# Attention: where a step holds no max tile, the values' product is issued in one piece behind the fourth score

## The chip, the cores and the metric

One core of a Trainium2 chip. The metric is the device time of one execution in microseconds; lower is better. Times of a kernel are medians over several executions, and the profile is of one further execution.

## The reference

An adaLN block with batch 1, T = 4096 tokens, D = 256: a causal attention with rotary embedding (16 heads of 16), then a second block that has its own attention (16 query heads, 4 key heads) and a mixture of experts.

```python
x = X                                                   # (1, 4096, 256)
h = layernorm(x) * (1 + ca) + sa
x = x + ga * attn(h)                                    # 16 heads, causal, softmax(q k^T / 4) v
h = layernorm(x) * (1 + cb) + sb
x = x + gb * ffn(h)

def ffn(x):
    x = x + attention(rmsnorm(x, g1))                   # 16 query heads, 4 key/value heads, causal
    return x + moe(rmsnorm(x, g2))                      # 4 experts, top 2
```

Both attentions run through the same function of the kernel, `attention`, called once for each.

## The kernel before

The kernel is a row of stages: projection with rotary embedding, attention, output projection, the same again for the second attention, then dispatch and experts. Each attention works on groups of four heads (GROUP = 4, four groups) and chunks of 512 queries (CHUNK, eight of them), 32 pairs of group and chunk. It has two streams of work:

- **Max tiles** (`max_tile`, L877 on TensorE, L818 on VectorE). Scores with queries on the partitions, 128 x 512, only to find each query's maximum: one matmul (L884), one reduction by VectorE (L822, L825). When a chunk's tiles are through, its maxima are turned by TensorE (`turn_rows`, L937), copied (L839, L841) and laid as two extra rows under the queries by DMA.
- **Units** (chunk n, key block b of 128 keys). `score` (L887) forms keys x queries for head h, one matmul of up to 512 queries (L899), two heads to a pair of PSUM banks `sT[p]`; the maximum is subtracted by the extra rows. On the four diagonal blocks (b < 4) only the queries from offset `off` on (384, 256, 128, 0) are computed, and two small matmuls (L904) add the mask. ScalarE takes one exp for each pair of heads (`exps`, L799) into `prob[:, u % 2]`, which has two places. `values` (L908) adds V^T x prob into `o_acc`, one matmul per head (L920), each head in its own strip of 32 output partitions. In the trace each of these float32 matmuls is two instructions.

`values` splits the 512 columns into halves. Its first piece waits for both exps of its unit, its last one raises `pv_done`, for which the exp two units on waits (L798), as `prob` has two places. When a chunk's last product is done, ScalarE copies `o_acc` to `o_sb` (L807), TensorE turns it (`turn_o`, L930), and VectorE divides by the sums (L852, L855).

The order on TensorE is fixed ahead in `steps_in_order` and `arranged` (L632 to L685): a planner with a cost for each tile and unit deals the max tiles out over steps with one unit each. A step scores its unit u and multiplies the values of unit u - 1. Towards the end of the last group no max tiles are left, and its steps are without tiles. Within a step TensorE's order is:

```python
for h in range(GROUP):
    for tile in step.tiles[len(step.tiles) * h // GROUP:len(step.tiles) * (h + 1) // GROUP]:
        max_tile(*tile)
    if step.unit is not None:
        score(*step.unit, h)
    if step.values is not None and h % 2:
        values(*step.values, h // 2)
```

So the first half of the product stands behind the second score, the second half behind the fourth. Scores 1 and 3 wait for the exp that frees their pair of banks (L898). After the product come `turn_o` and `turn_rows` where the step has them. In the second attention (`prepare`) SP also writes pads to DRAM behind the last scores of each chunk (L783, L785) and waits for all of them at the end (L786).

Of the kernel before, what the change touches and what calls it, by code (L numbers as in the profile page):

```python
# [17 lines left out]
GROUP = 4  # L18
# [11 lines left out]
CHUNK = 512  # L30
# [21 lines left out]
def adaln_program(nc, x, wqkv, rope, wo, g12, wmod, c_col, gate, w_all, ident, masks, tables, token_ids, pads, out):  # L52
# [540 lines left out]
    def attention(name, V, A, kv_heads, ident_b, neg_ident, mask_k, mask_q, prepare):  # L593
# [14 lines left out]
        chunks = [(g, c) for g in range(NGROUPS) for c in orders[g]]  # L608
        key_blocks = [[(TPC * c + TPC - 1 - b, (TPC - 1 - b) * P) for b in range(TPC)] + [(kb, 0) for kb in range(TPC * c - 1, -1, -1)]
                      for _, c in chunks]  # L610
        max_tiles = [[(s, j, h) for s in range(c, -1, -1) for j in range(TPC) for h in range(GROUP)] for _, c in chunks]
        unit0 = [sum(len(b) for b in key_blocks[:n]) for n in range(len(chunks) + 1)]

        def k_slot(g, s):

            return s if s or g % 2 == 0 else NCH

        def kh(h):
            return h if KH == GROUP else 0

        def width(n, s, j):
            return (j + 1) * P if s == chunks[n][1] else CHUNK
# [75 lines left out]
        with Space(name) as s:  # L698
# [23 lines left out]
            with nc.Block() as block:  # L722
# [146 lines left out]
                @block.tensor  # L869
                def _(pe):  # L870
                    def free_bank(i):

                        if i >= BANKS:
                            pe.wait_ge(item_taken, i - BANKS + 1)
                        return bank[i % BANKS]

                    def max_tile(i, n, b, j, h):  # L877
                        g, w, slot = chunks[n][0], width(n, b, j), k_slot(chunks[n][0], b)
                        if (j, h) == (0, 0):
                            if b == chunks[n][1]:  # L880
                                pe.wait_ge(q_max_in[n % QSLOTS], 16 * len(Q_PART) * (n // QSLOTS + 1))
                            pe.wait_ge(k_max_in[slot], 16 * len(K_PART) * ((g if b else g // 2) + 1))
                        out = free_bank(i)
                        nc.tensor.matmul(out[:, 0:w], Q[MAX_ROWS, n % QSLOTS, h, j * P:(j + 1) * P], K[MAX_ROWS, slot, kh(h), 0:w],  # L884
                                         start=True, stop=True).then_inc(item_ready, 1)

                    def score(n, b, h):  # L887
                        g, u, (kb, off), p = chunks[n][0], unit0[n] + b, key_blocks[n][b], h // 2
                        slot, at = k_slot(g, kb // TPC), kb % TPC * P
                        if h == 0:  # L890
                            if u == 0:
                                pe.wait_ge(ones_set, 1)
                            if b == 0:
                                pe.wait_ge(q_score_in[n % QSLOTS], 16 * len(Q_PART) * (n // QSLOTS + 1))
                                pe.wait_ge(rows_in, 32 * (n + 1))
                            pe.wait_ge(k_score_in[slot], 16 * len(K_PART) * ((g if kb // TPC else g // 2) + 1))
                        if h % 2 == 0 and u:
                            pe.wait_ge(exp_done, PAIRS * (u - 1) + p + 1)  # L898
                        mm = nc.tensor.matmul(sT[p][:, h % 2, off:CHUNK], K[SCORE_ROWS, slot, kh(h), at:at + P], Q[SCORE_ROWS, n % QSLOTS, h, off:CHUNK],  # L899
                                              start=True, stop=True)  # L900
                        if h % 2:
                            if b < TPC:
                                for hh in range(2):
                                    mm = nc.tensor.matmul(sT[p][:, hh, off:off + P], ident_b[:, :], mask_k[:, :], start=False, stop=True,  # L904
                                                          skip_group_check=True)
                            mm.then_inc(scores_ready, 1)

                    def values(n, b, half):  # L908

                        g, u, (kb, off) = chunks[n][0], unit0[n] + b, key_blocks[n][b]  # L910
                        first, last = max(off, half * CHUNK // 2), (half + 1) * CHUNK // 2
                        if first >= last:
                            return
                        if first == off:
                            if b == 0 and n:
                                pe.wait_ge(o_copied, n)
                            pe.wait_ge(exp_done, PAIRS * (u + 1))
                        for h in range(GROUP):
                            v = (g * GROUP + h if KH == GROUP else g) * VW
                            mm = nc.tensor.matmul(o_acc[32 * h:32 * h + VW, first:last], V[:, kb, v:v + VW], prob[:, u % 2, h, first:last],  # L920
                                                  start=b == 0, stop=True, skip_group_check=True)
                        if half:
                            mm.then_inc(pv_done, 1)

                    def turn_o(i, n):

                        pe.wait_ge(o_copied, n + 1)
                        out = free_bank(i)
                        for q in range(TPC):
                            tr = nc.tensor.transpose(out[:, q * P:(q + 1) * P], o_sb[:, q * P:(q + 1) * P], ident_f[:, :])  # L930
                        tr.then_inc(item_ready, 1)

                    def turn_rows(i, n):

                        pe.wait_ge(max_final, n + 1)
                        out = free_bank(i)
                        nc.tensor.matmul(out[0:GROUP * TPC, 0:P], row_max[:, :], neg_ident[:, :], start=True, stop=True).then_inc(item_ready, 1)  # L937

                    pe.wait_ge(o_clear, 1)
                    for step in steps:  # L940
                        for h in range(GROUP):
                            for tile in step.tiles[len(step.tiles) * h // GROUP:len(step.tiles) * (h + 1) // GROUP]:
                                max_tile(*tile)
                            if step.unit is not None:
                                score(*step.unit, h)
                            if step.values is not None and h % 2:
                                values(*step.values, h // 2)
                        if step.output is not None:
                            turn_o(*step.output)
                        if step.rows is not None:  # L950
                            turn_rows(*step.rows)
# [661 lines left out]
    with stack:  # L1613
# [15 lines left out]
        values = [tok_flat[:, 0:NT * kv * VW].rearrange("p (t e) -> p t e", t=NT) for kv in KVH]  # L1629
# [120 lines left out]
```

## Time and profile before

| | |
|---|---|
| median of 3 runs | 4147.6 us (4144.23 to 4147.64) |
| profiled execution | 4141.06 us |
| its span | 4139.2 us |
| TensorE matmul busy | 3936.2 us, 95% |
| VectorE busy | 3361.0 us, 81% |
| ScalarE busy | 2635.8 us, 64% |
| matmul instructions of L920 | 17408, 1340.3 us |
| mean granted TensorE clock | 0.946 |

The span runs from the first to the last instruction of the profiled execution. PE is TensorE's matmuls, PEld its weight loads, DVE VectorE, ACT ScalarE, SPq SyncE's queue. Starts are in us from the span's start. A matmul's end is modelled and matmuls overlap, so the distance from start to start tells what an instruction costs. A granted clock of 1.00 is 2.4 GHz, 0.50 is 1.2 GHz.

### The profile page before, as it was taken

The numbers are of one execution on the slowest core, as the hardware profiler recorded it, in microseconds if no ns is written. First come the engines' busy times: TensorE is split into PE (matmuls) and PEld (weight loads), VectorE is DVE, ScalarE is ACT, GpSimd is POOL, SyncE is SP. The second block draws the span as 40 slices with busy tenths as digits, with TensorE's granted clock in tenths as the row PEclk, the third lists the DMA queues.
The fourth block names the chain that finished last, engine by engine and source line by source line (L and its number), as shares of the span: only waits on it lengthen the run. The fifth ranks groups of instructions, "written<-read, shape, count | busy, mean of one in ns | idle before, by whom it ended". The sixth has DMA issues, their size and how long they took to land. (4 is left out here: it accounts for less than half of the span.)

```text
span 4139.2 us, 83705 instructions
## 1 busy us (share of the span) xinstructions
PE 3936.2 (95%) x32796; PEld 1960.1 (47%) x32796; DVE 3361.0 (81%) x7098; ACT 2635.8 (64%) x3047; POOL 370.4 (9%) x268
## 2 busy tenths in 40 slices
PE   7899999999999999968999999999999997699998
PEld 5643333333333333555433333333333334588887
DVE  6799999999999996177999999999999943456664
ACT  2227777778777777541477777787778774244443
POOL 3400000000000000053000000000000000622222
PEclk9869999999999999977799999999999998599999
DMA  4641121122111100244012111111110114345552
GB/s 171 146 68 25 36 40 28 25 55 48 25 36 32 21 13 13 89 166 107 11 44 57 49 43 40 33 25 36 39 40 14 24 27 167 121 127 130 133 133 53
DMA packets 150332, 257.72 MB, mean 62 GB/s; under 512 B 22210, under 2 KB 77890, under 8 KB 149059
## 3 DMA queue, kind: packets, MB, share of 16 engines
q1 hardware_dynamic: 135938, 233.89, 22.0%
q0 software_dynamic: 14016, 18.62, 2.4%
q8 instruction: 259, 4.24, 0.4%
q14 instruction: 119, 0.97, 0.1%
HBM read 192.92 MB, written 80.61 MB: 66 GB/s over the span
## 5 line engine op out<-in xcount | busy, mean ns | idle before, releaser
L799 ACT ACTIVATE att_prob<-att_sT 128x1024 f32<-128x1024 f32 (+3 forms) x2304 | 2198.2, 954 | 838.1 <-PE att_sT L899 419.8
L825 DVE TENSOR_REDUCE att_part_max<-att_s_max 128x1 f32<-128x512 f32 x3584 | 2200.2, 685 | 53.6 <-PE att_s_max L884 44.1
L884 PE MATMUL att_s_max<-att_K,att_Q 48*128 48x512 f32 (+3 forms) x4608 | 1711.1, 452 | 44.7 <-DMA att_K<-k_dram 29.1
L899 PE MATMUL att_sT<-att_Q,att_K 50*128 50x512 f32 (+3 forms) x4608 | 1646.0, 432 | 0.0
L920 PE MATMUL att_o_acc<-att_prob,tok_b 128*17 128x256 f32 (+1 forms) x17408 | 1340.3, 380 | 1.1 <-ACT att_prob L799 1.1
L884 PEld LDWEIGHTS att_s_max<-att_K,att_Q 48*128 48x128 f32 x4608 | 734.6, 192 | 935.4 <-DVE att_part_max L825 607.1
L899 PEld LDWEIGHTS att_sT<-att_Q,att_K 50*128 50x128 f32 x4608 | 693.9, 185 | 122.3 <-issue 105.8
L920 PEld LDWEIGHTS att_o_acc<-att_prob,tok_b 128*17 128x17 f32 x17408 | 289.1, 95 | 683.7 <-issue 333.9
L822 DVE CUSTOM_DVE_ANT_0 att_masked_s<-att_s_max,mask_q 128x128 f32<-128x128 f32 (+3 forms) x1024 | 448.2, 487 | 88.4 <-PE att_s_max L884 70.0
L1577 PE MATMUL moe_ps<-moe_YT,Wh 128*128 128x512 f32 x912 | 288.6, 398 | 2.4 <-DVE moe_YT L1478 2.4
L1461 ACT ACTIVATE moe_h<-moe_ps 128x512 f32<-128x512 f32 x114 | 68.4, 600 | 186.7 <-PE moe_ps L1577 186.7
L1539 DVE TENSOR_TENSOR moe_h<-moe_h,moe_ps 128x512 f32<-128x512 f32 x114 | 78.4, 687 | 128.3 <-ACT moe_h L1461 128.3
L1577 PEld LDWEIGHTS moe_ps<-moe_YT,Wh 128*128 128x128 f32 x912 | 165.4, 190 | 33.1 <-DVE moe_YT L1478 2.8
L1577 PE MATMUL moe_ps<-moe_YT,Wl 128*128 128x512 f32 x456 | 180.4, 396 | 0.0
L852 DVE RECIPROCAL att_recip<-att_s_max 128x16 f32<-128x16 f32 x64 | 16.5, 258 | 176.7 <-PE att_s_max L930 173.9
L1444 POOL DMA_INDIRECT out<-moe_back,moe_block_in x76 | 125.7, 1655 | 376.0 <-DVE moe_back L1531 358.6
L329 POOL TENSOR_SCALAR qkv_var<-qkv_mv 128x4 f32<-128x4 f32 x16 | 3.7, 229 | 1630.2 <-DVE qkv_mv L367 1630.2
L904 PE MATMUL att_sT<-mask_k,ident_b 128*128 128x128 bf16 x1024 | 147.9, 227 | 0.0
L1148 POOL MEMSET dispatch_ones<- 128x128 f32 x1 | 0.2, 210 | 1590.1 <-POOLq L140 1590.1
L1590 PE MATMUL moe_ps_y<-Wh,moe_hh 128*128 128x256 f32 x456 | 129.1, 283 | 1.4 <-DVE moe_hl L1547 1.4
L1590 PE MATMUL moe_ps_y<-Wh,moe_hl 128*128 128x256 f32 x456 | 128.3, 281 | 0.0
L1590 PE MATMUL moe_ps_y<-Wl,moe_hh 128*128 128x256 f32 x456 | 128.3, 281 | 0.0
(195 smaller groups left out, 2848.8 us busy)
## 6 DMA issues: line engine op xcount, KB each, us to landing
att_Q<-q_dram SPq DMA_DIRECT2D x384, 128.0 KB, 3.9
moe_raw<-w_all SPq DMA_DIRECT2D x102, 384.0 KB, 3.4
att_K<-k_dram SPq DMA_DIRECT2D x192, 128.0 KB, 4.0
sorted_dram<-pads SPq DMA_DIRECT2D x40, 528.0 KB, 4.9
q_dram<-qkv_parts SPq DMA_DIRECT2D x32, 512.0 KB, 3.2
moe_block_in<-sorted_dram SPq DMA_DIRECT2D x19, 528.0 KB, 5.8
k_dram<-qkv_parts SPq DMA_DIRECT2D x16, 512.0 KB, 2.8
att_K<-k_dram SPq DMA_DIRECT2D x192, 32.0 KB, 1.9
```

Source lines behind the costliest of these rows:

```text
L799: nc.scalar.activation(prob[:, u % 2, 2 * p:2 * p + 2, off:CHUNK], sT[p][:, :, off:CHUNK], ACT.Exp, scale=DH ** -0.5).then_inc(exp_done, 1)
L822: nc.vector.tensor_tensor_reduce(masked_s[:, i % BANKS, 0:w], bank[i % BANKS][:, 0:w], mask_q[:, CHUNK - w:CHUNK], 1.0, 2 * HIDDEN_NEG, AL ...
L825: nc.vector.reduce_max(part_max[:, n % 2, h, j, b:b + 1], bank[i % BANKS][:, 0:w], AX.X).then_inc(item_taken, 1)
L884: nc.tensor.matmul(out[:, 0:w], Q[MAX_ROWS, n % QSLOTS, h, j * P:(j + 1) * P], K[MAX_ROWS, slot, kh(h), 0:w], start=True, stop=True).then_ ...
L899: mm = nc.tensor.matmul(sT[p][:, h % 2, off:CHUNK], K[SCORE_ROWS, slot, kh(h), at:at + P], Q[SCORE_ROWS, n % QSLOTS, h, off:CHUNK], start= ...
L904: mm = nc.tensor.matmul(sT[p][:, hh, off:off + P], ident_b[:, :], mask_k[:, :], start=False, stop=True, skip_group_check=True)
L920: mm = nc.tensor.matmul(o_acc[32 * h:32 * h + VW, first:last], V[:, kb, v:v + VW], prob[:, u % 2, h, first:last], start=b == 0, stop=True, ...
L1444: nc.gpsimd.indirect_dma_start(out, bass.IndirectOffsetOnAxis(block_in[:, b % INS, j, ID_AT:ID_AT + 1].bitcast(U32), 0), back[:, j, :], No ...
L1461: nc.scalar.activation(h[:, n % 2, :], ps_1[n % 2][:, :], ACT.Silu).then_inc(silu_done, 1)
L1539: nc.vector.tensor_tensor(h[:, n % 2, :], h[:, n % 2, :], ps_3[n % 2][:, :], ALU.mult).then_inc(multiplied, 1)
L1577: mm = nc.tensor.matmul(bank[n % 2][:, :], w, YT[b % 2][:, q, k, :], start=(k == 0 and (p, q) == products[0]), stop=(k == KD - 1 and (p, q ...
L1590: mm = nc.tensor.matmul(ps_y[:, j, :], (hh, hl)[p][:, n % 2, j * P:(j + 1) * P], (Wh, Wl)[q][:, held(n, DOWN, D)], start=first, stop=True, ...
```

## The change

In a step that holds max tiles nothing changes: the product comes in two halves, behind the second and the fourth score. In a step that holds none it comes in one piece behind the fourth score. `values` has a further argument, the number of parts.

```diff
-                    def values(n, b, half):
+                    def values(n, b, half, parts):
                         g, u, (kb, off) = chunks[n][0], unit0[n] + b, key_blocks[n][b]
-                        first, last = max(off, half * CHUNK // 2), (half + 1) * CHUNK // 2
+                        first, last = max(off, half * CHUNK // parts), (half + 1) * CHUNK // parts
                         if first >= last:
                             return
...
-                        if half:
+                        if last == CHUNK:
                             mm.then_inc(pv_done, 1)
...
-                            if step.values is not None and h % 2:
-                                values(*step.values, h // 2)
+                            if step.values is not None and step.tiles and h % 2:
+                                values(*step.values, h // 2, 2)
+                            if step.values is not None and not step.tiles and h == GROUP - 1:
+                                values(*step.values, 0, 1)
```

## Rows read from the trace of the kernel before

**Rows 1.** The page: busy us, share of the span and instructions of each engine.

```profile
PE 3936.2 (95%) x32796; PEld 1960.1 (47%) x32796; DVE 3361.0 (81%) x7098; ACT 2635.8 (64%) x3047; POOL 370.4 (9%) x268
```

**Rows 2.** Stretch by line, L884 then L920: PE and PEld busy, clock, DMA.

```profile
3369.00:3453.00 84.00, 0.00 (x0) 0.00 (x0) 1.00 0.09 25
3369.00:3453.00 84.00, 38.80 (x516) 8.48 (x512) 1.00 0.09 25
```

**Rows 3.** Timeline, second attention's end: start, us, what [idle before <- releaser].

```profile
3369.81 0.41 PE L920 MATMUL att_o_acc<-att_prob,tok_b 128*17 128x256 f32 x4
...
3382.51 0.73 PE L899 MATMUL att_sT<-att_Q,att_K 50*128 50x512 f32 x2
...
3383.17 0.63 PE L920 MATMUL att_o_acc<-att_prob,tok_b 128*17 128x256 f32 x8
3383.28 1.02 ACT L799 ACTIVATE att_prob<-att_sT 128x1024 f32<-128x1024 f32 x1 [0.19 <-PE att_sT L899]
...
3383.73 0.73 PE L899 MATMUL att_sT<-att_Q,att_K 50*128 50x512 f32 x2
...
3384.39 0.63 PE L920 MATMUL att_o_acc<-att_prob,tok_b 128*17 128x256 f32 x8
...
3394.12 0.41 PE L920 MATMUL att_o_acc<-att_prob,tok_b 128*17 128x256 f32 x4
```

**Rows 4.** Timeline of the second attention's last steps and the next stage's start.

```profile
3450.29 0.73 PE L899 MATMUL att_sT<-att_Q,att_K 50*128 50x512 f32 x2
...
3452.49 0.51 SPq L783 DMA_DIRECT2D sorted_dram<-pads  x1
3452.50 1.02 ACT L799 ACTIVATE att_prob<-att_sT 128x1024 f32<-128x1024 f32 x1 [0.20 <-PE att_sT L904]
...
3453.58 1.06 PE L920 MATMUL att_o_acc<-att_prob,tok_b 128*17 128x256 f32 x16 [0.56 <-ACT att_prob L799]
...
3456.33 0.42 DVE L855 TENSOR_TENSOR tok_a<-att_s_max,att_recip 128x256 f32<-128x256 f32 x1
3461.32 0.41 SPq L974 DMA_DIRECT2D out_W<-wo  x1
```

**Rows 5.** Timeline, a window cut so that a second score stands alone.

```profile
3421.32 0.39 PE L899 MATMUL att_sT<-att_Q,att_K 50*128 50x512 f32 x1
```

**Rows 6.** Timeline around a half of 128 columns.

```profile
3431.93 0.29 PE L904 MATMUL att_sT<-mask_k,ident_b 128*128 128x128 bf16 x2
...
3432.15 0.41 PE L920 MATMUL att_o_acc<-att_prob,tok_b 128*17 128x128 f32 x8
...
3432.49 0.50 PE L899 MATMUL att_sT<-att_Q,att_K 50*128 50x512 f32 x1
```

**Rows 7.** Timeline where a chunk ends and the next one's diagonal begins.

```profile
3425.00 0.29 PE L904 MATMUL att_sT<-mask_k,ident_b 128*128 128x128 bf16 x2
...
3425.26 0.63 PE L920 MATMUL att_o_acc<-att_prob,tok_b 128*17 128x256 f32 x8
...
3427.39 0.28 PE L904 MATMUL att_sT<-mask_k,ident_b 128*128 128x128 bf16 x2
...
3427.60 0.50 PE L899 MATMUL att_sT<-att_Q,att_K 50*128 50x256 f32 x2
...
3430.05 1.57 ACT L799 ACTIVATE att_prob<-att_sT 128x768 f32<-128x768 f32 x2 [1.10 <-PE att_sT L904]
```

**Rows 8.** Groups by shape, 3369 to 3453 us, ScalarE: count, busy, mean ns, idle before.

```profile
L799 ACT ACTIVATE att_prob<-att_sT 128x768 f32<-128x768 f32 x6 | 4.7, 812 | 3.3 <-PE att_sT L904 3.3
```

**Rows 9.** Timeline of the first attention's end.

```profile
1717.06 0.42 DVE L855 TENSOR_TENSOR tok_a<-att_s_max,att_recip 128x256 f32<-128x256 f32 x1
1720.18 0.40 SPq L974 DMA_DIRECT2D out_W<-wo  x1
```

**Rows 10.** Waits of SP's queue, 3440 to 3462 us: total, times, longest.

```profile
SPq L722 <- DMA out<-pads: 4.3, 1, 4.3
```

**Rows 11.** A later stretch, all engines: PE, PEld, DVE, ACT, POOL, clock, DMA.

```profile
3525.00:3620.00 95.00, 55.72 (x248) 52.09 (x248) 47.68 (x216) 21.93 (x42) 62.56 (x59) 0.50 0.30 112
```

## Prediction

> **What bounds the kernel now.** I read the page's head first: the span is 4139.2 us of an execution of 4141.06 us, and TensorE is busy 95% of it, VectorE 81%, ScalarE 64% [rows 1]. The share is no proof, since matmul ends are modelled, so the next question is where the change acts. It acts in steps that hold no max tile. Counting through the planner (steps_in_order with its costs, then arranged) gives 598 steps per attention, of which 41 hold no max tile and 39 of these have a values' product: two early in the last group's last stretch and 37 in a row at the end. Of the 39, 30 have a key block of full width (offset 0), three each the offsets 128, 256 and 384. With offset 256 or 384 the first half was empty before, and the second stood behind the fourth score already: nothing changes. So 33 steps per attention change, 66 in all; 17408 instructions of line 920 become 17408 - 66 x 8 = 16880, for every head's matmul is two instructions in the trace.
>
> The busy time by stretch, of lines 884 and 920 alone, confirms the place: from 3369 to 3453 us line 884 does not occur at all, and line 920 has 512 weight loads [rows 2]. By the count of steps it should have 26 full steps and three of offset 128 at 16 instructions and six at 8, which is 512. The granted clock is 1.00 in it, the 2.4 GHz level.
>
> The timeline of this stretch shows the rhythm [rows 3]. Two scores, a half of the product (8 instructions), two scores, the other half. The product's first halves at 3369.81 and 3394.12 us [rows 3] are ten steps apart: 2.431 us for a step, so 1.216 us for two scores and a half product. ScalarE runs one exp of 1.02 us in each 1.216 us and then waits 0.19 us for the scores. TensorE has no gap. The product's first half carries an exp as its releaser, but the exp that started at 3383.28 ended at 3384.30, and the half began at 3384.39, 0.09 us behind; where such a wait is real, at the attention's end, it begins 0.06 us behind (3452.50 + 1.02 to 3453.58) [rows 3, 4]. So TensorE's own issue bounds the stretch, with the exps 0.03 us from being late.
>
> **The change, priced.** The step's parts come from starts in the timeline. A half of 256 columns takes 0.56 us from its start to that of the next score (3383.17 to 3383.73), two scores 0.66 us to the start of the product (3383.73 to 3384.39) [rows 3]. Two scores span 0.73 us, one alone 0.39 [rows 5], so the second starts 0.34 behind the first, and the product 0.32 behind the second. With the rhythm's 1.216 us less 0.659 for the scores the half is 0.557. A half of 128 columns takes 0.34 us (3432.15 to 3432.49; beside 0.557 I take 0.345, within what two decimals allow) [rows 6]. So 128 columns cost 0.212 us, and each piece has a fixed part of 0.13 us.
>
> One piece of 512 columns is then 0.345 + 3 x 0.212 = 0.981 us, against 2 x 0.557 = 1.114: 0.133 us less. Against that the third score now follows the second at 0.34, where the product followed at 0.32: 0.01 to 0.02 us back. I take 0.117 us as the gain of a plain full step, which goes from 2.431 to 2.314. What this price leans on is that 512 columns go on as 128 and 256 do. Does the fixed part really belong to a piece between scores? In the last step, where both halves stand together, 16 instructions span 1.06 us against 0.63 for 8 [rows 4]: the second half adds 0.43 us, which is 256 columns at the rate above and no fixed part. It is paid for changing between scores and products, once per piece, and the change takes away one of two pieces.
>
> Sum for one attention. (a) 26 plain full steps at 0.117: 3.04 us. (b) Three full ones whose scores open the next chunk, with masks between: the mask is followed by scores (3427.39 to 3427.60 [rows 7]) or product alike some 0.21 us later, so the whole 0.13 stays; moreover the first half waited there (mask at 3425.00, product at 3425.26, against 3431.93 to 3432.15 where nothing is awaited), 0.04 us [rows 6, 7]. 3 x 0.17 = 0.52 us. (c) Of offset 128: 0.345 + 0.557 = 0.902 become 0.345 + 2 x 0.212 = 0.769; two of them, 0.26 us. The third is the step before the last, (d): its exp of scores 3 and 4 started 2.21 us behind its first score (3450.29 to 3452.50) [rows 4]. Now the two exps are next to each other: the first 0.99 us behind the first score as now, the second 0.975 later at the earliest, thus 1.965, or 0.245 us earlier. The last product, awaiting it, gains as much, plus 0.02 for eight long instructions in place of sixteen. One attention: 3.04 + 0.52 + 0.26 + 0.26 = 4.1 us.
>
> The spacing 0.975 has its own working: two exps of 768 columns, the second of which does not wait, span 1.57 us and each lasts 0.812, so they start 0.76 apart [rows 7, 8]; one of 1024 lasts 0.21 longer [rows 3, 8].
>
> Does the exp come in time? In a new step of 2.31 us the scores start at 0, 0.34, 0.67, 1.01 and the product at 1.33. The first exp starts at 0.77 (3382.51 to 3383.28 [rows 3]), the second at 1.75, ending at 2.77. The next step's third score, at 2.31 + 0.67 = 2.98, needs it by 2.92 with the 0.06 above: 0.15 us to spare. The product at 2.31 + 1.33 needs no more. The exps wait for the product two units back, which ends ahead of the first score. The output turn, its copy and the rows come behind the product as before. No wait is added, and SP's and GpSimd's queues keep their order.
>
> Does the gain reach the end? Behind the first attention the next stage starts 2.70 us after VectorE's last work (1717.06 + 0.42 to 1720.18), and that work hangs on the last product: all of 4.1 us passes [rows 9]. Behind the second it starts 4.57 us after (3456.33 + 0.42 to 3461.32) [rows 4]; SP waits 4.3 us for the landing of out<-pads [rows 10], issued behind the last scores [rows 4]. Those come early by (a) + (b) + (c) and by the last step's 2.20 - 1.87 = 0.33 us (scores 0, 0.34, two masks to 0.88, the same again 1.76, the last mask's end and 0.04): 3.82 + 0.33 = 4.15 us. Sum: 8.25 us, 0.20%. From 4141.06 that is 4132.8; the shown runs lie higher, median 4147.6 (4144.23 to 4147.64), and from it I predict 4139.3 us.
>
> **Rivals.** (1) ScalarE takes over. No two exps of 1024 columns stand closer than about 1.2 us in these rows [rows 3]; should they need it, a step would be 2 x 1.21 = 2.42 and the gain 0.01 us a step; between that and mine, 0.07. Total 0 to 5 us, 4142.6 to 4147.6. The 768 wide pair speaks against it. Chance 0.15.
> (2) Nothing is saved: 512 columns cost what two pieces do, or cover was there that I don't see. 4147.6. Against it the 1.06 us of the last step. Chance 0.06.
> (3) The gain is larger: the change to the product costs on its way in too, and the third score, no longer behind a product, follows the second after 0.21 us (its 512 columns at one per cycle of 2.4 GHz, the least that can be) rather than 0.34. That is at most 0.13 us more a step, 66 x 0.25 = 16 us, 4131.6. Scores 1 and 2, which have no product between them, are 0.34 apart already, against it. Chance 0.05. The Trainium skill (TensorEngine Tiling (Array Packing), Key Properties) says that a change of tiling mode drains TensorE; the way out shows such a price here, the way in does not.
> (4) Slower: everything behind an attention is shifted by 4 or 8 us, and the stages behind it run partly at the lower granted clock, as the 95 us at 0.50 from 3525 on, in which TensorE is busy 56 [rows 11]. Should such a stretch last longer, at half speed it costs at most half its added length; to turn 8.3 us into as much loss it would take 33 us more, a third of a stretch. 4156. TensorE's busy share there changes nothing by this edit. Chance 0.05; that it shifts a few us either way is in my range.
>
> **How the numbers follow.** What I expect (0.69) is 8.25 us with 6.5 to 10.5 around it, 4137 to 4141; the limit that this kernel's measurement can tell from no change, 0.2%, is 8.3 us and lies in its middle. Bounds of the step's gain: 0.07 (exps nearly at today's pace) and 0.17 (all steps like those of (b)), thus 4.6 to 11.2 us; the shown runs differ among themselves by 3.4. Range 4133.5 to 4147: it takes in nearly all of rival 1 and leaves out rivals 2, 3 and 4 (0.16) and a little of rival 1 and of my own case. Faster: 0.69 x 0.52 + 0.05 + 0.02 = 0.43. Slower: 0.05. Same: the rest, 0.52.
>
> **What would show it.** 16880 instructions of line 920, of them 480 of 512 columns and 48 of 384. In the stretch without max tiles: four scores 0.34 apart, a product 0.98 to the next score, steps 2.31 apart; exps in pairs 0.975 apart with one wait of about 0.36 us a step; the third score without a releaser. Steps of 2.43 with exps back to back would be rival 1, a product of 1.11 rival 2, a third score 0.21 behind the second rival 3. The distance from 3369 to 3453 shrinks by about 4 us, and nothing in steps with max tiles moves. I am wrong if the third score waits for an exp, or if the lower clock's stretches differ by tens of us.

## The result: 0.43% faster, twice what was forecast

| | median | runs |
|---|---|---|
| before | 4144.53 us | 6, 4142.75 to 4147.64 |
| changed | 4128.17 us | 6, 4122.75 to 4132.46 |
| ratio | 0.9957 | 95% interval 0.9945 to 0.9969 |

The gain is 16.4 us by the medians, with an interval of 13 to 23 us, where 8.25 was forecast; 4128.17 lies below the range of 4133.5 to 4147. The two profiled executions, of 4141.06 and 4131.47 us, are only 9.6 us apart. Why both numbers are right is told below.

The head of the page of the changed kernel, and from its busy time by stretch the lines 884 and 920 within the second attention's steps without max tiles:

```profile
span 4129.6 us, 82649 instructions
PE 3928.9 (95%) x32268; PEld 1953.8 (47%) x32268; DVE 3362.0 (81%) x7098; ACT 2629.5 (64%) x3047; POOL 370.3 (9%) x268
...
L920 PE MATMUL att_o_acc<-att_prob,tok_b 128*17 128x256 f32 (+2 forms) x16880 | 1329.6, 387 | 0.8 <-ACT att_prob L799 0.8
```

```profile
3366.00:3436.00 70.00, 0.00 (x0) 0.00 (x0) 1.00 0.10 30
3366.00:3436.00 70.00, 30.96 (x256) 4.25 (x256) 1.00 0.10 30
```

TensorE has 528 matmuls fewer, 16880 on line 920 as counted. Its busy share is the same 95%: the share says nothing about the gain, in the stretch that became faster it was full before and is full now. The clock is 1.00 in both [rows 2].

The timeline of the same stretch (start, us, engine, line; the last bracket is the idle time before it and who ended it), changed kernel. The last three lines are of windows cut so that two, three and four scores fall into them:

```profile
3366.53 1.05 PE L920 MATMUL att_o_acc<-att_prob,tok_b 128*17 128x512 f32 x8
3367.51 1.38 PE L899 MATMUL att_sT<-att_Q,att_K 50*128 50x512 f32 x4
3368.16 0.29 PEld L899 LDWEIGHTS att_sT<-att_Q,att_K 50*128 50x128 f32 x2 [0.36 <-ACT att_prob L799]
3368.28 1.94 ACT L799 ACTIVATE att_prob<-att_sT 128x1024 f32<-128x1024 f32 x2 [0.17 <-PE att_sT L899]
3368.82 1.05 PE L920 MATMUL att_o_acc<-att_prob,tok_b 128*17 128x512 f32 x8
3370.27 0.29 PEld L899 LDWEIGHTS att_sT<-att_Q,att_K 50*128 50x128 f32 x2 [0.17 <-ACT att_prob L799]
3370.57 1.94 ACT L799 ACTIVATE att_prob<-att_sT 128x1024 f32<-128x1024 f32 x2 [0.35 <-PE att_sT L899]
3370.93 1.05 PE L920 MATMUL att_o_acc<-att_prob,tok_b 128*17 128x512 f32 x8
...
3369.81 0.73 PE L899 MATMUL att_sT<-att_Q,att_K 50*128 50x512 f32 x2
3369.81 0.96 PE L899 MATMUL att_sT<-att_Q,att_K 50*128 50x512 f32 x3
3369.81 1.19 PE L899 MATMUL att_sT<-att_Q,att_K 50*128 50x512 f32 x4
```

The product of 512 columns lasts 0.98 us to the next score (3366.53 to 3367.51), as worked out. But the steps are not 2.31 us. From product to product they are 2.29 (3366.53 to 3368.82) and 2.11 (to 3370.93) in turn, 2.20 on average, against 2.431 before [rows 3]: 0.231 us gained, not 0.117. In the step of 2.11 the third and the fourth score each start 0.23 us behind the one before them (0.73, 0.96, 1.19), in the step of 2.29 the four scores take 0.19 us more in all, and the third one's weight load waits for an exp: it starts 0.65 us behind the first score (3367.51 to 3368.16) where it starts 0.46 behind it in the step of 2.11 (3369.81 to 3370.27). There too the row names an exp, but the step is no longer than without any such wait (the narrow exps below).

The timeline of the last steps and of the next stage's start, changed kernel, for [rows 4, 9], of the second attention:

```profile
3440.41 0.73 PE L899 MATMUL att_sT<-att_Q,att_K 50*128 50x512 f32 x2
...
3442.26 0.51 SPq L783 DMA_DIRECT2D sorted_dram<-pads  x1
...
3443.39 1.05 PE L920 MATMUL att_o_acc<-att_prob,tok_b 128*17 128x512 f32 x8 [0.38 <-ACT att_prob L799]
...
3446.13 0.42 DVE L855 TENSOR_TENSOR tok_a<-att_s_max,att_recip 128x256 f32<-128x256 f32 x1
3451.40 0.41 SPq L976 DMA_DIRECT2D out_W<-wo  x1
```

and of the first attention:

```profile
1711.51 0.42 DVE L855 TENSOR_TENSOR tok_a<-att_s_max,att_recip 128x256 f32<-128x256 f32 x1
1714.63 0.40 SPq L976 DMA_DIRECT2D out_W<-wo  x1
```

**The gain by stage.** I call tail the time from the start of an attention's last max tile (before 1626.16 and 3365.42 us, changed 1627.22 and 3361.84) to the next stage's first DMA (1720.18 and 3461.32; 1714.63 and 3451.40). Before the tails last 94.02 and 95.90 us, now 87.41 and 89.56. The two changed steps ahead of the last max tile give 0.44 and 0.46 us more. That is 7.0 us and 6.8 us, 13.8 us in all. Between the max tiles of the two kernels the distance stays the same to 0.15 us through each of the long stretches with max tiles: nothing moves there.

### The profile page after: what moved, and what is told of

It is laid out like the page before. It is cut to its first block and busy times, and to the rows that moved or that the text cites. A ratio compares the mean times of both kernels' runs of the same rounds, so it can differ in the third digit from the quotient of the medians.

```text
span 4129.6 us, 82649 instructions
## 1 busy us (share of the span) xinstructions
PE 3928.9 (95%) x32268; PEld 1953.8 (47%) x32268; DVE 3362.0 (81%) x7098; ACT 2629.5 (64%) x3047; POOL 370.3 (9%) x268
## 5 line engine op out<-in xcount | busy, mean ns | idle before, releaser
L884 PE MATMUL att_s_max<-att_K,att_Q 48*128 48x512 f32 (+3 forms) x4608 | 1713.7, 453 | 45.1 <-DMA att_K<-k_dram 29.5
L899 PE MATMUL att_sT<-att_Q,att_K 50*128 50x512 f32 (+3 forms) x4608 | 1639.5, 432 | 0.0
L920 PE MATMUL att_o_acc<-att_prob,tok_b 128*17 128x256 f32 (+2 forms) x16880 | 1329.6, 387 | 0.8 <-ACT att_prob L799 0.8
L884 PEld LDWEIGHTS att_s_max<-att_K,att_Q 48*128 48x128 f32 x4608 | 735.7, 192 | 938.6 <-DVE att_part_max L825 618.0
L899 PEld LDWEIGHTS att_sT<-att_Q,att_K 50*128 50x128 f32 x4608 | 695.4, 186 | 134.2 <-issue 105.5
L920 PEld LDWEIGHTS att_o_acc<-att_prob,tok_b 128*17 128x17 f32 x16880 | 280.2, 95 | 664.4 <-issue 336.1
L1549 DVE TENSOR_TENSOR moe_hl<-moe_h,moe_hh 128x512 fp32r<-128x512 f32 x114 | 78.8, 691 | 60.9 <-ACT moe_hh L1465 60.9
```

Of the source, the lines that this page charges most:

```text
L1549: nc.vector.tensor_tensor(hl[:, n % 2, :], h[:, n % 2, :], hh[:, n % 2, :].bitcast(F32), ALU.subtract).then_inc(lo_done, 1)
```

## Experiments

Tails measured in the same way, in us. "Steps" is the distance from product to product or its equal in a steady stretch at full clock.

| kernel | tail 1 | tail 2 | steps |
|---|---|---|---|
| before | 94.02 | 95.90 | 2.43 |
| changed | 87.41 | 89.56 | 2.29 and 2.11 in turn |
| changed, again | 87.41 | 89.35 | |
| both halves behind the fourth | 87.54 | 89.26 | 2.29 and 2.11 in turn |
| one piece behind the second | 143.05 | 146.57 | 2.82, then half clock |
| the same, again | 137.75 | 150.58 | 2.82, then half clock |
| changed, narrow exps | 85.06 | 87.14 | 2.11 |
| before, narrow exps | 93.65 | 95.68 | 2.43 |
| one piece up to three tiles | 88.48 | 89.23 | |

### The changed kernel again

No edit.

> The changed kernel once more, for the size of the gain and for the stretches at the lower clock. In its first profile the stretches without max tiles are 7.0 and 6.8 us shorter, counted to the next stage's start, and everything else follows that of before but for 1.9 and 2.7 us lost where the first two long stretches at half clock last one and two records longer. Theory: the tails are again 7.0 and 6.8 us shorter to 0.1 us, the other differences come and go at the ends of the half clock stretches, and the median lies 13 to 16 us under the one before (ratio 0.9962 to 0.9968). Rival: part of the 16 us of the first timing comes from elsewhere in steady stages; then starts drift against before in the stages with max tiles.

Measured: 4127.20 us, ratio 0.9959 (0.9946 to 0.9973), 16.6 us under the 4143.77 us of before beside it: a little more than the 13 to 16 expected. The tails with their two early steps are 7.0 and 7.0 us shorter than before, the second one 0.2 us more than the 6.8 expected. There is no drift in the stages with max tiles, and nearly all other differences arise at the ends of two stretches at half clock. The busy time by stretch of all engines (the clock is the first number after POOL), two windows of the kernel before:

```profile
285.00:287.00 2.00, 2.00 (x16) 0.65 (x12) 1.16 (x3) 0.89 (x2) 0.00 (x0) 0.50 0.00 0
290.00:292.00 2.00, 2.00 (x24) 0.60 (x22) 1.73 (x3) 1.27 (x2) 0.00 (x0) 1.00 0.01 4
```

of the changed kernel's first profile:

```profile
285.00:287.00 2.00, 2.00 (x16) 0.65 (x12) 1.15 (x3) 0.89 (x2) 0.00 (x0) 0.50 0.00 0
290.00:292.00 2.00, 2.00 (x14) 0.65 (x12) 1.29 (x2) 1.02 (x1) 0.00 (x0) 0.50 0.00 0
```

and of its second:

```profile
285.00:287.00 2.00, 2.00 (x24) 0.88 (x24) 2.00 (x5) 1.63 (x2) 0.00 (x0) 1.00 0.00 0
```

The same work of the first attention's start gets its full clock later or earlier from execution to execution. It cost the first profile 1.9 us and won the second 2.7 us; at the second attention's start both lost 2.7 and 2.8 us against before. So a pair of profiles differs by several us without any cause in the change: 9.6 us the one time, 13.9 the other. The change itself is what the tails show, 13.8 and 14.0 us, inside the interval of the timing. Of the further 2.5 us between that and the medians no row shows a place, and the interval allows for it.

### Both halves behind the fourth score

```diff
                             if step.values is not None and not step.tiles and h == GROUP - 1:
-                                values(*step.values, 0, 1)
+                                values(*step.values, 0, 2)
+                                values(*step.values, 1, 2)
```

> In steps without max tiles both halves stand behind the fourth score, one directly behind the other; 17408 instructions of the product as before. Theory of the order (a score right behind a product bears a weight load of 0.107 us uncovered, and the change back costs 0.13 us once per place, not per piece): same as the changed kernel within 0.03 us a step, steps of 2.20 us on average, tails 6.5 to 7 us shorter than before each. Rival, the piece count (a piece has a fixed price of 0.13 us wherever it stands, as the prediction priced it): steps 0.13 us longer than the changed kernel's, tails only about 2.5 us shorter each.

Measured: 4125.30 us, ratio 0.9958 (0.9944 to 0.9971), the tails 6.5 and 6.6 us shorter than before: the changed kernel's gain whole, with 17408 instructions. Its timeline:

```profile
3368.52 1.38 PE L899 MATMUL att_sT<-att_Q,att_K 50*128 50x512 f32 x4
...
3369.83 1.06 PE L920 MATMUL att_o_acc<-att_prob,tok_b 128*17 128x256 f32 x16
...
3370.81 1.19 PE L899 MATMUL att_sT<-att_Q,att_K 50*128 50x512 f32 x4
```

Sixteen short instructions take 0.98 us to the next score, as eight long ones do. The one piece is worth nothing; the order is worth everything.

### One piece behind the second score, twice

```diff
-                            if step.values is not None and not step.tiles and h == GROUP - 1:
+                            if step.values is not None and not step.tiles and h == 1:
```

> In steps without max tiles the one piece stands behind the second score instead of the fourth; TensorE has the same instructions and as many changes between scores and products as in the changed kernel, since scores 3, 4 and the next 1, 2 now stand together. Theory (the exps set what the order may be): the product now needs an exp whose scores were issued only one pair earlier: from score 3 0.77 us to the exp, 1.02 for it, 0.06, then 0.98 for the product, steps of 2.83 us, 0.40 us longer than before, the whole some 26 to 30 us slower than before. Rival (TensorE's count of instructions or of changes alone sets the time): as the changed kernel, 14 us faster than before.

Measured, a single execution: 4249.31 us, 105 us more than before, where 26 to 30 were expected. At full clock the theory held. Timeline:

```profile
1642.54 1.18 PE L899 MATMUL att_sT<-att_Q,att_K 50*128 50x512 f32 x4
1643.30 1.94 ACT L799 ACTIVATE att_prob<-att_sT 128x1024 f32<-128x1024 f32 x2 [0.88 <-PE att_sT L899]
...
1644.38 1.05 PE L920 MATMUL att_o_acc<-att_prob,tok_b 128*17 128x512 f32 x8 [0.66 <-ACT att_prob L799]
...
1645.36 1.19 PE L899 MATMUL att_sT<-att_Q,att_K 50*128 50x512 f32 x4
```

Four scores in a group here too, 0.23 us apart, and one product in a step; but the product waits 0.66 us for its exp, and a step lasts 2.82 us. What I had not foreseen is the clock. By stretch, all engines:

```profile
1628.00:1652.00 24.00, 19.96 (x122) 7.23 (x114) 2.23 (x9) 16.86 (x18) 0.00 (x0) 1.00 0.00 1
1656.00:1760.00 104.00, 99.48 (x369) 37.28 (x362) 2.04 (x6) 44.83 (x55) 0.00 (x0) 0.50 0.02 5
...
3446.00:3560.00 114.00, 108.96 (x402) 40.76 (x398) 2.04 (x6) 49.28 (x59) 0.00 (x0) 0.50 0.06 18
```

After a stretch in which TensorE was busy 20 of 24 us the granted clock went to the 1.2 GHz level and stayed there for the rest of the tail, and so it did in the second one. Was it chance? The same kernel once more:

> The same kernel as the one with one piece behind the second score, once more. In its first profile TensorE's granted clock fell to 0.50 at 1655 us and at 3444 us, within the tails and some 25 us into the steps of 2.82 us, for 123 and 130 us, which made up most of the 108 us lost. Theory (the fall belongs to this order, in which TensorE waits 0.65 us in each step): both falls come again in the tails, and the time is 90 to 110 us above before. Rival (a chance event of that execution): the clock stays at 1.00 in at least one tail, and the time is 26 to 70 us above before.

Measured, a single execution: 4239.54 us, 98 us more than before, and the clock fell in both tails again:

```profile
1663.00:1760.00 97.00, 88.78 (x327) 32.41 (x326) 2.72 (x8) 40.15 (x48) 0.00 (x0) 0.50 0.00 1
...
3424.00:3560.00 136.00, 124.13 (x450) 45.54 (x446) 2.73 (x8) 56.73 (x67) 0.00 (x0) 0.50 0.08 23
```

Four falls in four tails with this order; in the tails of before and of the changed kernel, where TensorE has no gap, the clock stays at 1.00 up to the attention's last product. The four tails are 44 to 55 us longer than before. At full clock the waiting would be 0.39 us a step, some 13 us; the rest, some 31 to 42 us, is the clock.

### Narrow exps, with the change and without

```diff
+                    tailed = {unit0[st.unit[0]] + st.unit[1] for st in steps if st.unit is not None and not st.tiles}
+
                     def exps(u, off):
+                        if u in tailed and off == 0:
+                            off = P
```

Both of these kernels leave a part of the weights out: the full exps of the steps without max tiles compute 384 of each head's 512 columns.

> The changed kernel, but in steps without max tiles the full exps leave out the first 128 of 512 columns of each head (that part of the weights stays what an earlier unit left there). ScalarE's exp takes 0.81 instead of 1.02 us, TensorE's instructions are the same. Theory (every second step's third score waits for an exp, and its weight load is then uncovered): no wait is left, all steps last 2.105 us instead of 2.11 and 2.29 in turn, each tail 2.0 to 2.8 us shorter than the changed kernel's. Rival (the alternation is TensorE's own, by a buffer's place or its queue): steps go on as 2.11 and 2.29 in turn, and the tails are as long as the changed kernel's.

Measured, a single execution: 4125.38 us; the tails 2.4 us shorter than the changed kernel's each. Every plain step is now 2.11 us, and no third score waits:

The timeline (its lines stand 4 further down, L903 for L899, L924 for L920):

```profile
3366.61 1.05 PE L924 MATMUL att_o_acc<-att_prob,tok_b 128*17 128x512 f32 x8
...
3367.59 0.76 PEld L903 LDWEIGHTS att_sT<-att_Q,att_K 50*128 50x128 f32 x4 [0.85 <-issue]
3367.59 1.19 PE L903 MATMUL att_sT<-att_Q,att_K 50*128 50x512 f32 x4
...
3368.72 1.05 PE L924 MATMUL att_o_acc<-att_prob,tok_b 128*17 128x512 f32 x8
...
3370.82 0.62 PE L924 MATMUL att_o_acc<-att_prob,tok_b 128*17 128x512 f32 x4
```

The alternation is the exps'. The same edit to the kernel before:

> The kernel before (halves behind the second and the fourth score), with the exps of the full blocks in steps without max tiles narrowed to 384 of 512 columns, as in the run before with the changed kernel; part of the weights is left out. Theory (before the change TensorE's own issue set the pace, 2.431 us a step, and a step's 0.326 us down to the 2.105 of the narrow changed kernel are its price of the second place between scores): steps stay 2.43 us and each tail as long as before within 0.3 us. Rival (the exps set the pace before too, being only 0.03 us from late): steps get shorter by 0.05 us or more, each tail by 1.5 us or more.

Measured, a single execution: 4143.65 us; tails 0.4 and 0.2 us shorter than before, the first a little more than the 0.3 allowed. Part of it is seen in the three steps that open a chunk, whose first half waited for an exp before: 2.28 us instead of 2.33. The plain steps are as long as before with an exp of 0.81 us:

```profile
3373.59 0.63 PE L924 MATMUL att_o_acc<-att_prob,tok_b 128*17 128x256 f32 x8
3373.70 0.81 ACT L803 ACTIVATE att_prob<-att_sT 128x768 f32<-128x768 f32 x1 [0.40 <-PE att_sT L903]
...
3374.81 0.63 PE L924 MATMUL att_o_acc<-att_prob,tok_b 128*17 128x256 f32 x8
```

From half to half 1.22 us: TensorE's issue set the pace before, as the prediction said. Both narrow kernels together give TensorE's own price without the exps: 2.43 against 2.11 us a step, 0.32 for the second place between scores.

### One piece in all steps

```diff
-                            if step.values is not None and step.tiles and h % 2:
-                                values(*step.values, h // 2, 2)
-                            if step.values is not None and not step.tiles and h == GROUP - 1:
+                            if step.values is not None and h == GROUP - 1:
                                 values(*step.values, 0, 1)
```

> One piece behind the fourth score in all steps, also in those that hold max tiles. TensorE saves the second place between scores and product in some 1050 more steps, as before the tails. Theory: if TensorE bounds these steps (busy 99% there), up to 0.2 us a step are gained; VectorE is busy 95% in this stretch, so at most about 5% of 1357 us for each attention can come, 60 us, and no less than the 0.98 us in which no max tile is issued may leave VectorE waiting with three banks: I expect 20 to 80 us faster in all than the changed kernel. Rival (the steps with max tiles need their tiles spread evenly, VectorE starves during the long piece and exps come later): equal to the changed kernel or slower by up to 60 us.

Measured: 4306.03 us, ratio 1.0393 (1.0379 to 1.0408). It is 179 us slower than the changed kernel's 4127.20. The expectation was far off; the rival was right, and by more than the 60 us it allowed. Timeline of a step with four max tiles, one piece everywhere:

```profile
1002.78 2.48 DVE L825 TENSOR_REDUCE att_part_max<-att_s_max 128x1 f32<-128x512 f32 x4 [0.20 <-PE att_s_max L884]
...
1003.53 0.18 PEld L884 LDWEIGHTS att_s_max<-att_K,att_Q 48*128 48x128 f32 x1 [0.71 <-DVE att_part_max L825]
1003.53 0.49 PE L884 MATMUL att_s_max<-att_K,att_Q 48*128 48x512 f32 x1 [0.32 <-DVE att_part_max L825]
...
1003.96 1.05 PE L920 MATMUL att_o_acc<-att_prob,tok_b 128*17 128x512 f32 x8
```

Four max tiles come close together, and there are three banks: the fourth waits 0.32 us for VectorE to free the first. During the long product VectorE runs out of tiles and waits 0.20 us. The step lasts 2.69 us (products at 1001.27 and 1003.96). The changed kernel, which has halves in such steps, takes 2.43 us for one:

```profile
1008.01 0.62 PE L920 MATMUL att_o_acc<-att_prob,tok_b 128*17 128x256 f32 x8
...
1010.44 0.63 PE L920 MATMUL att_o_acc<-att_prob,tok_b 128*17 128x256 f32 x8
```

Over the some 810 steps with four tiles the median is 2.69 against 2.44, 0.25 us more. The one place saves here as elsewhere, but the fourth tile and score start 0.71 us behind the third (1002.82 to 1003.53) instead of 0.23, and the product 0.43 behind them instead of 0.32. The waits of the max tiles' matmuls for VectorE and of VectorE for them, from 2100 to 3300 us, one piece everywhere:

```profile
PE att_s_max L884 <- DVE att_part_max L825: 97.4, 309, 0.4
...
DVE att_part_max L825 <- PE att_s_max L884: 80.7, 335, 1.6
```

and in the changed kernel:

```profile
DVE att_part_max L825 <- PE att_s_max L884: 16.2, 39, 0.5
...
PE att_s_max L884 <- DVE att_part_max L825: 3.3, 21, 0.2
```

### One piece in steps of up to three max tiles

```diff
-                            if step.values is not None and step.tiles and h % 2:
+                            if step.values is not None and len(step.tiles) > 3 and h % 2:
                                 values(*step.values, h // 2, 2)
-                            if step.values is not None and not step.tiles and h == GROUP - 1:
+                            if step.values is not None and len(step.tiles) <= 3 and h == GROUP - 1:
                                 values(*step.values, 0, 1)
```

> The changed kernel with the rule widened: one piece behind the fourth score in steps with up to three max tiles. Beyond the 66 steps 56 more change, 28 in each attention, nearly all those in which a new chunk's first diagonal block is scored and the last full block of the old one is multiplied. With one piece everywhere a step of four tiles waited 0.31 us for a PSUM bank before its fourth tile; two or three tiles fit the three banks. Theory (the loss there was the banks alone): no wait for a bank here, 0.1 to 0.2 us a step, 6 to 11 us faster than the changed kernel, if VectorE, 95% busy in these stretches, has tiles to catch up with. Rival (VectorE sets the average pace there, the saved time turns into waits for banks in the next steps): within 3 us of the changed kernel.

Measured: 4123.91 us, ratio 0.9955 (0.9942 to 0.9969). Its max tiles drift steadily ahead of the changed kernel's, by 2.6 us over the first attention and 2.9 over the second: 0.1 us a step for the 56 steps, 5.5 us where 6 to 11 were expected. The changed kernel was not timed beside it on the same occasion (4128.17 and 4127.20 on others), so the medians alone, 3 to 4 us apart, would not separate them; the drift in the trace does. Its median is the lowest here, by an amount that the medians alone do not show. Its first tail is 1.1 us longer than the changed kernel's; the records show one short stretch of half clock within it.

## Why the prediction was wrong

**The step that failed is the price of a plain full step**, "I take 0.117 us as the gain": it is 0.231 us. Two readings in it were wrong, and they pulled in opposite ways. Of the 11.1 us by which 4139.3 lies above 4128.17, 8.1 are the gain; the other 3.1 are the median it was taken from, 4147.6 us, where the kernel before had 4144.53 in this timing.

First, "the third score now follows the second at 0.34". It follows at 0.23, and so does the fourth. The 0.34 between the first and the second score was not the price of a score. It holds the weight load of a first score that stands right behind a product and that nothing covers. The rows shown had the sign of it: a first score lasts 0.50 us [rows 6] where a second lasts 0.39 [rows 5], and the missing 0.11 lies ahead of its columns. That it is the load and not the change of kind is seen with one piece everywhere: the fourth max tile, which stands behind another of its kind but has waited, starts together with its weight load too and lasts 0.49 us (1003.53). In a group of four the load is borne once, in two groups of two twice. By TensorE's issue alone a step therefore goes from 2.43 to 2.11: 0.13 us for the product, as worked out (1.114 to 0.98), 0.09 at the third score (0.32, where a product stood behind the second, becomes 0.23) and 0.11 at the fourth (0.34 becomes 0.23). The narrow kernels confirm the sum, 0.32 to 0.33. The 0.09 is a price of the way into a product, which starts 0.32 us behind a score where the next score would start 0.23 behind it; the prediction's reading that the way in has no price was wrong. What the 0.09 and the product's 0.13 consist of, no run here tells.

The Trainium skill (TensorE: Matmul & The Clock Gate, Step-by-step: what each phase is for) says that the next tile's weights load while this tile's matmul runs. The trace agrees for scores behind scores: the third's load starts at 3370.27 while the first two scores, issued from 3369.81 on, are still running until 3370.54. Behind a product the first score's load and matmul start at the same time.

Second, "0.15 us to spare" for the exp. The exps behaved as I had it, a little better (0.92 us apart in a pair, not 0.975), but scores that come earlier need the banks earlier. With 0.34 + 0.12 us from a step's start to the third score's load, it is wanted at 2.11 + 0.46 = 2.57 us after the previous step's start; the exp of the second pair starts at 0.77 + 0.92 and ends at 2.71. It is late by 0.14 plus 0.05 to be seen. That step takes 0.19 us more, the next exp is then in time, and so on in turn. Over two steps the ring is: exp seen 0.05, third score to product 0.66, product 0.98, first score to exp 0.77, exp to exp 0.92, exp 1.02, together 4.40 us, the 2.29 + 2.11 measured. So a part of rival 3 (more than the product's own gain) came true, and a wait for the exps took some of it back. Rival 3 offered 0.13 us more a step than the product's gain, 0.25 in all. By TensorE's issue there were 0.20 more, 0.33 in all, as rival 3 had the third score's earlier start but not the fourth's. The exps took 0.09 back on average. Rival 1 did not come true as it stood: exps of 1024 columns do not need 1.2 us from start to start but 0.92. That rival 3's time, 4131.6, is the nearest to the 4128.17 measured is in part luck, as it leaves out both the fourth score's gain and the wait and counts from 4147.6.

**What held.** The count of steps and instructions (66 steps, 16880). The fixed price of a product belongs to its place and not to its piece: shown by both halves behind the fourth. TensorE's issue set the pace before. (b): the mask is followed by scores after 0.22 us, and the three steps that open a chunk fell from 2.33 to 2.21, 2.15 and 2.15 us, 0.16 on average where 0.17 was worked out. (c): the two steps fell by 0.13 each, as worked out. (d): the last product starts 2.98 us behind the last step's first score (3440.41 to 3443.39) against 3.29 before, 0.31 gained where (d) had 0.245; the pads' DMA is issued 1.85 us behind that score, where 1.87 was worked out, and SP's wait for its landing still ends the second attention (row below). With 26 plain steps at 0.231 in place of 0.117 the sum for one attention is 6.0 + 0.47 + 0.26 + 0.31 = 7.0 us, where the tails show 7.0 and 6.8: of the terms, (a) alone was far off.

```profile
SPq L722 <- DMA out<-pads: 4.6, 1, 4.6
```

Rival 2 is gone by the timing. Rival 4, a longer half clock stretch, moved profiles by up to 3 us at each of two places, at the first in both directions, as the range had allowed; the stretch named for it is the same length as before, with TensorE busy 55.77 of 95 us as against 55.72 [rows 11].

```profile
3516.00:3611.00 95.00, 55.77 (x243) 51.94 (x244) 47.78 (x216) 21.27 (x38) 63.38 (x59) 0.50 0.31 116
```

## What to carry to other kernels

Price a change of order on TensorE by the starts within each group, not by the mean of one pair: where the first matmul behind another kind is reported longer than the next, the difference is a weight load that a longer group would hide. Grouping matmuls of one kind pays until the next engine's ring closes, so when a step gets shorter, work out each wait's slack again with the new and not the old starts. Where tiles pass through a few banks, spread them: the same grouping that gave 0.23 us a step without max tiles cost 0.25 us a step with four of them.

## What the hardware showed beyond that

An order that left TensorE 0.66 us idle in each step of 2.82 us brought its granted clock from 2.4 to 1.2 GHz in four tails of four, which cost some 31 to 42 us in each, beside some 13 for the waiting itself. The steps of 2.11 to 2.43 us kept it at 2.4 GHz up to the last product in all the tails of the other kernels but for one stretch of 3.4 us. A weight load that nothing covers makes the matmul behind it last 0.50 us instead of 0.39 in the profile, be it behind a product or behind a wait. An exp of 1024 columns lasts 1.02 us but the next can start 0.92 us behind it.
